# State-space scan beside a quantized feed-forward: sums over states by accumulated transposes, and part of the multiplications by C on GpSimd

### What is the reference?

```python
xn = _layernorm(x)
# Mamba block: D = 1024 channels, N = 16 states, R = 32, K = 4
u, gate = jnp.split(xn @ W_in.T, 2, axis=-1)
u = silu(causal_conv(u, conv_w) + conv_b)
dt, Bm, Cm = jnp.split(u @ Wx.T, [R, R + N], axis=-1)      # each rms-normed
delta = softplus(dt @ Wdt.T + dt_bias)
def step(state, (d_t, B_t, C_t, u_t)):                     # over 1024 tokens
    state = exp(d_t[..., None] * A) * state + (d_t * u_t)[..., None] * B_t[:, None, :]
    return state, einsum('bdn,bn->bd', state, C_t)         # the sum over states
y = (ys + u * D_param) * silu(gate)
# feed-forward: 512 -> 2 x 1376 -> 512, weights dequantized from 4 bits
h = silu(xn @ w_gate) * (xn @ w_up)
out = x + y @ W_out.T + h @ w_down
```

### What does the change do?

- The sum: a pair's two 128x512 products are transposed in 128x128 pieces, all accumulated in one bank `YT`, whose partitions are tokens. `ud` is transposed in last, not first. ScalarE copies the bank to `ud`'s place (`take_sum`), and a new item "back" transposes it to channels again, into one of the three ring banks; VectorE multiplies that by the gate.
- C: pairs 1, 4 and 6 of every eight are multiplied by GpSimd; for those the scan writes to the slot in SBUF and not to PSUM, and ScalarE waits for the scan alone before it writes the next decay there. GpSimd also copies those pairs' last states in blocks that go on.
- The order: PE sums a pair two steps after its scan, not three; GpSimd writes input terms two steps ahead, not one; several step lists are shifted by one to three.

`pair_sum` was called for no step. In the diff a line of "..." stands for hunks left out: the helper that lists items (it adds `order += [("back", m, c) for c in at(BACK_STEP, r)]`), and the rename of `Y` to `YT`.

```diff
--- before.py
+++ after.py
@@ -35,7 +35,7 @@
 LENGTH = 1024
 BLOCKS = 4
 TOTAL = STEPS * BLOCKS
-BEFORE, AFTER = -26, 10
+BEFORE, AFTER = -26, 12
 
 NA, NB = 3, 4
 NSLOT = 5
@@ -45,13 +45,13 @@
 NRING = 3
 
 
-G_STEP = [-14, -12, -6, -4, 14, 16, 19, 21, 24, 26, 30]
+G_STEP = [-14, -12, -6, -4, 15, 17, 20, 22, 25, 27, 31]
 UP_STEP = [s + 1 for s in G_STEP]
-HIGH_STEP = [-11, -9, 13, 14, 18, 19, 23, 24, 28, 29, 33]
-GATE_STEP = [-13, -11, -2, 6, 14, 22, 30, 38]
-DOWN_STEP = [11, 16, 21, 26, 31, 36]
+HIGH_STEP = [-11, -9, 14, 15, 19, 20, 24, 25, 29, 30, 34]
+GATE_STEP = [-13, -10, -2, 6, 14, 22, 30, 38]
+DOWN_STEP = [12, 17, 22, 27, 32, 37]
 DOWN_OF = [(0, 1), (2, 3), (4, 5), (6, 7), (8, 9), (10,)]
-WOUT_STEP = [23, 38, 56, 70]
+WOUT_STEP = [23, 41, 56, 71]
 WOUT_OF = [(0, 1), (2, 3), (4, 5), (6, 7)]
 DTZ_STEP = [-7, 6, 20, 34]
 XT_STEP = [-25, -25, -24, -24]
@@ -62,14 +62,31 @@
 ROWS_STEP = -5
 LOAD_X_STEP = -60
 LN_STEP = -50
-STORE_STEP = [72, 72, 73, 73]
-RESIDUAL_STEP = [10, 10, 11, 11]
-NOT_PREADDED = set(range(TOTAL))
+STORE_STEP = [73, 73, 74, 74]
+RESIDUAL_STEP = [11, 11, 12, 12]
+BACK_STEP = [SPC * (c + 1) + 3 for c in range(NC)]
+
+POOL_PAIRS = (1, 4, 6)
 
 
 def at(steps, s):
 
     return [n for n, x in enumerate(steps) if x == s]
+
+
+def on_pool(s):
+
+    return s % SPC in POOL_PAIRS
+
+
+def pool_pairs(s):
+
+    return sum(on_pool(k) for k in range(s + 1))
+
+
+def vector_pairs(s):
+
+    return s + 1 - pool_pairs(s)
 
 
 def width(j):
...
@@ -228,13 +246,13 @@
         b_full = [sem(f"b_full{k}") for k in range(NB)]
         p_full = sem("p_full"); p_read = [sem(f"p_read{k}") for k in range(NRING)]
         exp_done = sem("exp_done"); dbu_done = sem("dbu_done"); scan_done = sem("scan_done")
-        p_done = sem("p_done"); pair_added = sem("pair_added"); nsum_done = sem("nsum_done")
-        kept = sem("kept")
+        p_done = sem("p_done"); pc_done = sem("pc_done"); yt_taken = sem("yt_taken"); nsum_done = sem("nsum_done")
+        kept = sem("kept"); kept_pool = sem("kept_pool")
         bb_full = [sem(f"bb_full{g}") for g in range(SPC)]
         cb_full = [sem(f"cb_full{g}") for g in range(SPC)]
         bc_stored = sem("bc_stored")
         sp_ready = sem("sp_ready"); delta_ready = sem("delta_ready"); du_ready = sem("du_ready")
-        ud_ready = sem("ud_ready"); y_gated = sem("y_gated"); yh_ready = sem("yh_ready"); yl_ready = sem("yl_ready")
+        ud_ready = sem("ud_ready"); yh_ready = sem("yh_ready"); yl_ready = sem("yl_ready")
         ge_done = sem("ge_done"); gate_e_done = sem("gate_e_done")
         hh_ready = sem("hh_ready"); hl_ready = sem("hl_ready")
         ln_full = sem("ln_full"); ln_var = sem("ln_var"); ln_pow = sem("ln_pow")
@@ -428,21 +446,24 @@
 
             def state_sum(s):
 
-                i, c, g = s // STEPS, s % STEPS // SPC, s % SPC
-                added = s not in NOT_PREADDED
+                c, g = s % STEPS // SPC, s % SPC
                 if g == 0:
-
-                    wait(pe, y_gated, s // SPC)
+                    wait(pe, yt_taken, s // SPC)
+                if on_pool(s):
+                    pe.wait_ge(pc_done, pool_pairs(s))
+                else:
+                    pe.wait_ge(p_done, vector_pairs(s))
+                for k in range(PAIR):
+                    for f in range(KT):
+                        last = nc.tensor.matmul(YT[:, f * P:(f + 1) * P], slots[:, s % NSLOT, k, f * P:(f + 1) * P],
+                                                ident, start=(g == 0 and k == 0 and f == 0), stop=False,
+                                                is_transpose=True, skip_group_check=True)
+                if g == SPC - 1:
                     pe.wait_ge(ud_ready, s // SPC + 1)
-                    nc.tensor.matmul(Y, ident, ud, start=True, stop=False, skip_group_check=True)
-                if added:
-                    pe.wait_ge(pair_added, len([k for k in range(s + 1) if k not in NOT_PREADDED]))
-                else:
-                    pe.wait_ge(p_done, s + 1)
-                pairs = 1 if added else PAIR
-                for k in range(pairs):
-                    last = nc.tensor.matmul(Y, ident, slots[:, s % NSLOT, k, :], start=False,
-                                            stop=(g == SPC - 1 and k == pairs - 1), skip_group_check=True)
+                    for f in range(KT):
+                        last = nc.tensor.matmul(YT[:, f * P:(f + 1) * P], ud[:, f * P:(f + 1) * P], ident,
+                                                start=False, stop=f == KT - 1, is_transpose=True,
+                                                skip_group_check=True)
                 last.then_inc(nsum_done, 1)
 
             def project(item, w):
@@ -496,6 +517,11 @@
                         pe.wait_ge(xdn_ready, m + 1)
                     nc.tensor.matmul(bank(item), WdtT[:, c * P:(c + 1) * P], xdn[:], start=True, stop=True,
                                      skip_group_check=True).then_inc(p_full, 1)
+                elif kind == "back":
+                    pe.wait_ge(yt_taken, NC * m + item[2] + 1)
+                    for f in range(KT):
+                        last = nc.tensor.transpose(bank(item)[:, f * P:(f + 1) * P], ud[:, f * P:(f + 1) * P], ident)
+                    last.then_inc(p_full, 1)
                 elif kind == "xt":
                     if item[2] == 0:
                         pe.wait_ge(ln_norm, m + 1)
@@ -515,7 +541,7 @@
                                      skip_group_check=True).then_inc(p_full, 1)
 
             for s in range(BEFORE, TOTAL + AFTER):
-                summed = s - 3
+                summed = s - 2
                 sums = 0 <= summed < TOTAL
                 if sums and summed % SPC > 0:
                     state_sum(summed)
@@ -580,7 +606,10 @@
                 m, c, g = s // STEPS, s % STEPS // SPC, s % SPC
                 if g == 0 and c % 2 == 0:
                     act.wait_ge(delta_ready, NC // 2 * m + c // 2 + 1)
-                wait(act, p_done, s - 1)
+                if s >= 2 and on_pool(s - 2):
+                    act.wait_ge(scan_done, s - 1)
+                elif s >= 2:
+                    act.wait_ge(p_done, vector_pairs(s - 2))
                 for k in range(PAIR):
                     n = g * PAIR + k
                     nc.scalar.activation(ps[:, s % 2 * PAIR + k, :], delta[:, c % 4, :], ACT.Exp,
@@ -588,17 +617,22 @@
 
             def y_high(m, c):
                 part = 2 + c % 2
-                act.wait_ge(y_gated, NC * m + c + 1)
+                wait_read(act, ("back", m, c))
                 if c >= 2:
                     wait_result(act, ("wout", m, c // 2 - 1, KT - 1))
                 elif m > 0:
                     wait_result(act, ("wout", m - 1, len(WOUT_OF) - 1, KT - 1))
                 nc.scalar.copy(hl[:, part, 0, :], gate[:, c % NGATE, :]).then_inc(yh_ready, 1)
 
+            def take_sum(m, c):
+
+                act.wait_ge(nsum_done, SPC * (NC * m + c + 1))
+                nc.scalar.copy(ud, YT).then_inc(yt_taken, 1)
+
             def skip_term(m, c):
                 chunk = NC * m + c
                 if chunk > 0:
-                    act.wait_ge(nsum_done, SPC * (chunk - 1) + 1)
+                    wait_result(act, ("back", (chunk - 1) // NC, (chunk - 1) % NC))
                 act.wait_ge(u_ready, chunk + 1)
                 nc.scalar.activation(ud, u_slot(m, c), ACT.Copy, scale=dpar[:, c:c + 1]).then_inc(ud_ready, 1)
 
@@ -674,7 +708,10 @@
                 wait(act, dbu_done, STEPS * m - SPC + g + 1)
                 act.dma_start(B_bc[:, g * PAIR:(g + 1) * PAIR, :],
                               bc_dram[g * PAIR:(g + 1) * PAIR, :].partition_broadcast(P)).then_inc(bb_full[g], 16)
-                wait(act, p_done, STEPS * m - SPC + g + 1)
+                if m > 0 and on_pool(g):
+                    act.wait_ge(pc_done, pool_pairs(STEPS * m - SPC + g))
+                elif m > 0:
+                    act.wait_ge(p_done, vector_pairs(STEPS * m - SPC + g))
                 act.dma_start(C_bc[:, g * PAIR:(g + 1) * PAIR, :],
                               bc_dram[N + g * PAIR:N + (g + 1) * PAIR, :].partition_broadcast(P)
                               ).then_inc(cb_full[g], 16)
@@ -703,6 +740,10 @@
                 act.dma_start(oacc[:, t, :], x_tok[m, t]).then_inc(rows_full[t], 16)
 
             def others(s):
+                for m, r in blocks_at(s):
+                    for c in range(NC):
+                        if r == SPC * (c + 1) + 2:
+                            take_sum(m, c)
                 for m, r in blocks_at(s):
                     for t in at(STORE_STEP, r):
                         store_rows(m, t)
@@ -741,9 +782,9 @@
                     if 0 <= r - ROWS_STEP < SPC:
                         rows(m, r - ROWS_STEP)
                     for c in range(NC):
-                        if r == SPC * c - 2:
+                        if r == SPC * c + 4:
                             skip_term(m, c)
```

(52 more changed lines are left out.)

### Where does the old version spend its time?

How to read it: one execution, slowest core, us unless ns; L and a number is a source line. 1 busy time by engine, 2 the same in 40 slices (tenths; PEclk the granted TensorE clock), 3 DMA queues, 4 the chain that set the end, 5 groups by cost and what they waited for, 6 DMA issues and landing times.

```text
span 1643.9 us, 13579 instructions
## 1 busy us (share of the span) xinstructions
PE 1325.1 (81%) x4334; PEld 832.5 (51%) x4334; DVE 1288.5 (78%) x1530; ACT 703.4 (43%) x1108; POOL 871.4 (53%) x464
## 2 busy tenths in 40 slices
PE   2266886789898976989898967989899878898766
PEld 2164652556565533656465534665565445564333
DVE  1489528967999787858999797968998878688985
ACT  1123635342556434433464534434564543435331
POOL 2026227554766464645665565646575655456652
PEclk8555899899999988989999988999999998999979
DMA  8986646233223272323123452333221722330101
GB/s 272 260 285 267 242 127 246 102 116 109 67 97 103 86 261 90 128 77 119 64 104 102 143 189 106 114 115 106 74 93 65 287 82 92 115 111 21 39 0 39
DMA packets 77867, 210.25 MB, mean 128 GB/s; under 512 B 23620, under 2 KB 23752, under 8 KB 77280
## 3 DMA queue, kind: packets, MB, share of 16 engines
q1 hardware_dynamic: 55552, 163.45, 29.0%
q10 hardware_dynamic: 22244, 45.93, 8.1%
HBM read 175.41 MB, written 33.95 MB: 127 GB/s over the span
## 4 chain that ended last, share of the span: by engine, by line
DVE 37%; PE 34%; issue 10%; POOL 8%; ACT 5%; DMA 3%; ACTq 2%; SPq 1%; DVEq 0%; POOLq 0%
PE ps L380 18%; DVE ps L963 16%; PE ps L444 10%; DVE work L980 10%; POOL work L787 6%; PE ps L437 3%; DVE work L1015 2%; DMA weight_units<-delta 2%; PE ps L509 2%; DVE ps L1030 2%; PE ps L497 1%; ACTq L546 1%; DVE du L944 1%; DMA bc_all<-bc_rows 1%; DVE gate L986 1%
## 5 line engine op out<-in xcount | busy, mean ns | idle before, releaser
L787 POOL TENSOR_TENSOR work<-bc_all,du 128x1024 f32<-128x1024 f32 x256 | 607.3, 2380 | 549.5 <-PE ps L444 541.7
L444 PE MATMUL ps<-work,cst 128*128 128x512 f32 x1024 | 498.5, 624 | 26.6 <-DVE work L980 26.6
L586 ACT ACTIVATE ps<-delta,A_sb 128x512 f32<-128x512 f32 x512 | 332.7, 682 | 380.3 <-DVE work L980 379.8
L963 DVE TENSOR_TENSOR_SCAN ps<-ps,carry,work 128x512 f32<-128x512 f32 x256 | 324.5, 1280 | 94.0 <-POOL work L787 47.1
L963 DVE TENSOR_TENSOR_SCAN ps<-ps,work 128x512 f32<-128x512 f32 x256 | 310.6, 1221 | 85.8 <-ACT ps L586 52.7
L444 PEld LDWEIGHTS ps<-work,cst 128*128 128x128 f32 x1024 | 204.2, 202 | 262.2 <-issue 209.0
L980 DVE TENSOR_TENSOR work<-ps,bc_all 128x1024 f32<-128x1024 f32 x256 | 310.0, 1211 | 0.0
L380 PE MATMUL ps<-xT,ring_b 128*128 128x512 f32 (+1 forms) x1056 | 277.3, 412 | 9.2 <-DVE conv L1032 6.3
L380 PEld LDWEIGHTS ps<-xT,ring_b 128*128 128x128 f32 (+1 forms) x1056 | 197.4, 188 | 77.5 <-issue 21.3
L380 PE MATMUL ps<-xT,ring_a 128*128 128x512 f32 x768 | 208.5, 426 | 27.0 <-DVE work L1015 18.3
L380 PEld LDWEIGHTS ps<-xT,ring_a 128*128 128x128 f32 x768 | 153.4, 201 | 75.6 <-DVE work L1015 20.0
(11 more groups left out here) (128 smaller groups left out, 1171.4 us busy)
## 6 DMA issues: line engine op xcount, KB each, us to landing
ring_b<-weight_units SPq DMA_DIRECT2D x120, 512.0 KB, 3.3
ring_a<-weight_units SPq DMA_DIRECT2D x96, 512.0 KB, 3.3
bc_all<-bc_rows ACTq DMA_DIRECT2D x64, 512.0 KB, 7.3
weight_units<-work SPq DMA_DIRECT2D x14, 512.0 KB, 3.2
weight_units<-delta SPq DMA_DIRECT2D x14, 512.0 KB, 3.7
weight_units<-xT SPq DMA_DIRECT2D x13, 512.0 KB, 3.4
weight_units<-ring_a SPq DMA_DIRECT2D x13, 512.0 KB, 3.0
bc_all<-L_ffn_qweight_gu SPq DMA_DIRECT2D x8, 688.0 KB, 16.8
```

The lines of the kernel that those rows point to most:

```text
L444: last = nc.tensor.matmul(Y, ident, slots[:, s % NSLOT, k, :], start=False, stop=(g == SPC - 1 and k == pairs - 1), skip_group_check=True)
L586: nc.scalar.activation(ps[:, s % 2 * PAIR + k, :], delta[:, c % 4, :], ACT.Exp, scale=A_sb[:, c, n:n + 1]).then_inc(exp_done, 1)
L787: nc.gpsimd.tensor_tensor(slots[:, s % NSLOT], B_bc[:, g * PAIR:(g + 1) * PAIR, :], du[:, c % 2, :].unsqueeze(1).broadcast_to([P, PAIR, T] ...
L963: ins = nc.vector.tensor_tensor_scan(state, state, slots[:, s % NSLOT, k, :], carry[:, n:n + 1] if carried(m) else 0.0, ALU.mult, ALU.add)
```

### What were the times without the change?

| what | value |
|---|---|
| median of 3 runs | 1643.73 us (1641.23 to 1647.06) |
| the profiled execution | 1645.66 us, span 1643.9 us |
| PE busy | 1325.1 us (81%) |
| VectorE (DVE) busy | 1288.5 us (78%) |
| GpSimd (POOL) busy | 871.4 us (53%) |
| ScalarE (ACT) busy | 703.4 us (43%) |
| chain that ended last | DVE 37%, PE 34%, issue 10%, POOL 8%, ACT 5% |
| granted TensorE clock, mean | 0.897 of full speed |

### What did the forecast say?

No engine was taken as full; mutual waiting, mostly at chunk ends, fills the rest of each 40 us chunk. Saving 3.4 us in each of 32 chunks, about 110 us, gave 1535 us, range 1475 to 1605.

### Did it help?

Faster: a run takes 8.0% less time than it did.

The changed kernel took 1513.36 us (median of 4 runs, 1511.74 to 1514.63) against 1644.09 us before: ratio 0.9204, 95% interval 0.9185 to 0.9224, 131 us less. The forecast was 1535 us, 1475 to 1605.

A forecast was written before the change was run, and what follows sets the result against it.

The forecast's parts named there:

- PE falls from 34.5 to about 27 us a chunk of eight steps: Pair sums on PE: eight transposes for four records save about 0.9 us a step, 7 us a chunk.
- What was said of the skip term: On PE, what is saved on the skip term pays for bringing the sum back.
- VectorE loses 116 us of products, GpSimd gains them at 2.38 us each: Three multiplications of 1.21 us leave VectorE each chunk, 33.5 to about 30; GpSimd gains three at about 2.38 us.
- GpSimd as full as VectorE, with some of the removed wait coming back: GpSimd goes from 22.5 to about 30 us a chunk; some of the removed wait returns as wait for GpSimd.
- The time of a chunk, 36 to 37 us, 3.4 us less: Steady part: a 40 us chunk takes 36 to 37 us; 3.4 us times 32 chunks is about 110 us.
- 5 to 6 us left of today's 6.5: Waiting per chunk in the steady part, mostly at chunk ends: 5 to 6 us remain of 6.5.
- its range of 27 to 31: Work per chunk of PE, VectorE and GpSimd after the change: all three between 27 and 31 us.
- The waits at chunk ends: PE waits 121.9 us in all for the gated product before the next sum; GpSimd waits 541.7 us for PE.
- The other side, GpSimd stalling the scans by 1.5 us for each of its 96 pairs: Late GpSimd multiplications hold slots and stall scans, 144 us against 110 saved, ending near 1680 us; slower given 0.07.

### Why was the prediction right?

The time fell by 131 us, from 1644.1 to 1513.4, because three things came together: the new hand-over of the sum with the new order, less PE time for the sums, and products by C moved from VectorE to GpSimd. No single one is the cause. Starting from the kernel before and adding them in one order:

| step | us | gain | VectorE idle, us |
|---|---|---|---|
| before | 1642 to 1644 | | 355.4 |
| new hand-over and order; PE and VectorE as busy as before | 1590.4 | 52 | 302.6 |
| and half the transposes (8 a step, not 16) | 1549.8 | 41 | 265.3 |
| and three products by C in eight on GpSimd | 1513.4 | 36 | 327.0 |

The second row is the changed kernel with every slot transposed twice and all products by C on VectorE: PE was busy 1319.6 us (1325.1 before) and VectorE 1286.1 us (1288.5 before). In the other order, GpSimd's products bring only 7 us while PE is full (1590.4 to 1583.0), and PE's relief then 70 us (1583.0 to 1513.4). The hand-over was measured in one order only, as the first. The largest single part of the gain is thus PE's time or the hand-over, by the order in which they are counted, and 29 us of it (36 less 7) come only when PE and VectorE are both relieved.

VectorE's idle time, its span less its busy time, says what each part did. The hand-over and PE's relief took away waits, 53 and 37 us. The products moved to GpSimd took 100.5 us of work off VectorE, but 61.7 us of waits came back.

**PE falls from 34.5 to about 27 us a chunk of eight steps: right in kind, too large.** The prediction set the whole duration of four matmul records, 1.88 us, against the pace of transposes, four every 0.44 us, and took 0.9 us a step for the saving, 230 us. The groups measured 498.5 us before and 305.7 us after, 193 us less. A lone group of eight transposes takes 1.09 us by the trace, so a step saves 0.8 us, whole duration against whole duration. What was said of the skip term held: adding it took 46.5 us before, and adding it and bringing the sum back 21.3 + 22.0 us after. PE's whole busy time fell by 173 us (1325.1 to 1151.9), 5.5 us a chunk and not 7.5. That error did not reach the forecast, which went by the fullest engine. With the transposes of the changed kernel done twice, PE was busy 1326.3 us, and the kernel took 1583.0 us, so that PE time did bind.

**VectorE loses 116 us of products, GpSimd gains them at 2.38 us each: right.** VectorE's products fell from 310.0 to 193.3 us; GpSimd's took 227.7 us for 96, 2.37 us each. Without them on GpSimd the kernel took 1549.8 us.

**GpSimd as full as VectorE, with some of the removed wait coming back: right in sum, but not as a wait for GpSimd.** VectorE and GpSimd are busy 84% and 80% of the steady stretch. The 61.7 us came back as waits of VectorE for ScalarE and PE (scans waited 108.0 us for ScalarE's decays and not 89.4); its scans waited 3.7 us for input terms. What delayed ScalarE and PE in turn was not followed. PE waits 102.7 us for GpSimd's products, but this takes the place of waits for VectorE's: before all its sums PE waited 173.5 us without GpSimd's products and 175.8 us with them.

**The time of a chunk, 36 to 37 us, 3.4 us less: right in kind, 0.9 us too small a gain.** The prediction took the steady part as 1290 us, 40 us a chunk, filled to 33.5 us by VectorE. The input terms start from 245.1 to 1619.2 us before, and from 245.5 to 1481.9 after; between these (stretch, its us, PE, PEld, DVE, ACT, POOL, granted clock, DMA share, GB/s), first before and then after:

```profile
245.10:1619.20 1374.10, 1164.41 (x3730) 711.54 (x3729) 1146.33 (x1307) 622.06 (x969) 799.74 (x402) 0.94 0.31 109
245.50:1481.90 1236.40, 988.47 (x4913) 791.49 (x4912) 1038.55 (x1161) 632.78 (x996) 1024.10 (x543) 0.90 0.35 121
```

Over 255 steps, times eight, a chunk fell from 43.1 to 38.8 us, by 4.3 us. VectorE's busy time in it fell from 36.0 to 32.6 us, by 3.4, and its idle time from 7.1 to 6.2 us, by 0.9. The prediction had put the waits at "5 to 6 us left of today's 6.5", 0.5 to 1.5 less: that term was right. The mis-sized term is the busy one. The prediction said that VectorE falls by 3.5 us, but its sum went from 33.5 to 31, the top of its range of 27 to 31, and so counted 2.5. The 0.9 us missing there are 29 us over 32 chunks; less the 3.9 us by which the tail grew, that is about the 22 us between 1535 and 1513. The levels were off as well, all three engines at 31.0 to 32.6 us after; that this did little harm, because only differences entered, is in part luck.

The waits at chunk ends went the way that the prediction said. The path before, at one chunk end, picked from the timelines of PE, VectorE and GpSimd (start us, us, group, then the idle time before it and what ended it):

```profile
786.84 3.60 PE L444 MATMUL ps<-work,cst 128*128 128x512 f32 x8
795.68 0.67 DVE L986 TENSOR_TENSOR gate<-ps,gate 128x512 f32<-128x512 f32 x1
796.40 1.38 PE L437 MATMUL ps<-raw_ud,cst 128*128 128x512 f32 x2 [4.25 <-DVE gate L986]
801.03 4.68 POOL L787 TENSOR_TENSOR work<-bc_all,du 128x1024 f32<-128x1024 f32 x2 [6.33 <-PE ps L444]
803.49 1.29 DVE L963 TENSOR_TENSOR_SCAN ps<-ps,carry,work 128x512 f32<-128x512 f32 x1 [3.63 <-POOL work L787]
```

PE has summed the chunk by 790.4 us, but VectorE, which runs its own program in order, comes to the gate product only at 795.68. PE cannot start the next sum before; so slots stay full; so GpSimd cannot write an input term; so the scan waits. In the whole run PE waited 121.9 us for gate products. ScalarE's copy of 0.58 us takes VectorE out of this path, and with PE's and VectorE's work put back to what it was, PE's wait for that copy was 29.7 us, scans waited 1.2 us for input terms and not 79.5, and the kernel took 52 us less than before.

**The other side, GpSimd stalling the scans by 1.5 us for each of its 96 pairs: did not happen.** Scans waited for input terms under 4 us in all.

What stays open: how the 52 us divide. They hold ScalarE's copy, the skip term summed last, the sum two steps after its scan, the shifted step lists, and whatever it changes that PE transposes twice instead of multiplying by the identity. With the sums as matmuls, the new hand-over and order, and all products by C on VectorE, the kernel took 1644.7 us, no less than before; but that edit had also moved an input of the gate product from PSUM to SBUF, and VectorE spent 45 us more on these products, while its idle time fell by 44 us. The same hand-over without that fault was not run with matmul sums. The lead of two steps is no part of the gain: with one step, as before, the changed kernel took 1495.8 us, 17.6 us less. Why the longer lead costs is not settled either. GpSimd's product done before its input term, still with a lead of two, cut PE's wait for the products from 102.7 to 59.0 us, as the shorter lead did (62.5 us), but gave 1519.4 us: GpSimd then waited 86.6 us for scans and not 17.4.

### What carries over to other kernels?

When several engines are each 80% full in a ring of slots, look first at the one instruction per chunk that frees the accumulation bank: it sets when the next chunk's sum starts, and on a full engine that works in order it can come late, here 5 us after the sum was done. A short copy by an engine with room, with the order around it, brought 52 us here; halving the transposes brought 41 to 70 us. Relief of one engine paid in full here only once the next fullest was relieved too (7 us or 36, 41 us or 70), so measure the parts in both orders before one of them is called the cause. Adding slack to a producer, here a lead of two steps for one, is to be tried on its own: it cost 17.6 us. And read a wait that has vanished against the idle time of the whole engine: 76 us of waiting for input terms went, but VectorE was idle only 28 us less.

### What did the runs show of the hardware?

A VectorE product of 128x512 with one input in PSUM took 0.67 us (669 to 692 ns in 32 executions). With both inputs in SBUF it took 668 to 6764 ns, median 1436, and the longest ended only once GpSimd paused. The Trainium skill says this in "SBUF — State Buffer", "SBUF: two separate sides": a VectorE instruction with two SBUF inputs and a GpSimd instruction that reads SBUF exclude each other for the whole instruction, whichever starts first. The trace agrees in the case where GpSimd was first: a product of 6.63 us that starts inside one GpSimd instruction and is done only 0.55 us after the end of the last of those that follow without a pause. The scans and the products by C read one input from PSUM and were not stretched: 1276 against 1280 ns and 1208 against 1211 ns, though GpSimd is busy 73% of the span and not 53%.

A float32 sum over tiles is cheaper on PE as accumulated transposes than as matmuls with the identity: 0.11 us per 128 columns of a 128-row tile (4 in 0.44 us) against 0.86 to 0.94 us for 512 columns in two records, about half. Here it needs a way back, 4 transposes and one ScalarE copy of 0.58 us per chunk.

The granted clock rose here with more float32 transposes on PE. With all products by C on VectorE, it was 0.91 and 0.89 in two stretches of 300 us (from 600 and from 1000 us) with 8 transposes a step, and 0.98 and 0.97 with 16, nothing else being changed; over the whole span 0.839 and 0.917. With GpSimd's products in place it was 0.94 and 0.92 with 8 and 0.97 and 0.98 with 16. The Trainium skill, "TensorE: Matmul & The Clock Gate", "What's actually happening", says that the gate follows how busy TensorE has been, and the trace agrees: PE was busy 76% of the span with 8 and 83 to 84% with 16. Some of what PE's relief saves is so given back at the lower clock. The same 2736 records of the large projections kept PE busy 698.6 us with 16 transposes a step and 738.9 us with 8 (all products by C on VectorE), so about 40 us are given back there, an estimate from these sums.
